# Cross-attention values, query projections, load order and score banks in a decoder layer

## The edit

Self-attention's prologue computes six halves of rotary items ahead of the first maximum (`AHEAD`), and no cross values. x and head 2's operands are loaded after head 0's shift is placed and no longer before the key stores. The context and the value weights are loaded again at the end of self-attention, and the 13 tiles of cross values are computed at every fourth maximum of the cross prologue. The last four query projections are computed before the cross maxima. In head 15 of each attention, scores from the 13th on use the four banks of the maxima ring as well, seven in all.

```diff
--- before.py
+++ after.py
@@ -66,6 +66,7 @@
 HALF = N // 2
 SUM_AT = 2
 LEAD = 5
+WIDE = 4 * (SUM_AT + 1)
 RING = 3
 PRING = 12
 XRING = CT * N // QB
@@ -475,7 +476,7 @@
         NVX = NXP // P
         beside_rope = 2 * (BESIDE - NOW)
         beside_keys = beside_rope + NPREP - BESIDE
-
+        AHEAD = 6
         EARLY = NPREP + 4
 
         def bank_of(i):
@@ -484,16 +485,16 @@
                 return B[2 * (i % 2)]
             return B[6 + i % 2] if i < EARLY else B[i % 2]
 
-        def queries_beside(n, at):
-
-            return [EARLY + (n - at) // 4] if at <= n < at + 16 and n % 4 == at % 4 else []
-
         def values_beside(n):
 
-            if n < beside_rope:
-                return []
-            first = (n - beside_rope) if n < beside_keys else beside_keys - beside_rope + 3 * (n - beside_keys)
-            return list(range(min(first, NVX), min(first + (1 if n < beside_keys else 3), NVX)))
+            return [n // 4] if n % 4 == 0 and n // 4 < NVX else []
+
+        def score_bank(plan, u, h, c):
+
+            if h < H - 1 or u < WIDE:
+                return S[(c * plan.nu + u) % SBANKS]
+            n = (u - WIDE) % (SBANKS + 2 * RSLOTS)
+            return R1[n] if n < 2 * RSLOTS else S[(c * plan.nu + WIDE + n - 2 * RSLOTS) % SBANKS]
 
         def head_steps(engine, body):
 
@@ -510,7 +511,7 @@
             sp.dma_start(cosS, cosT).then_inc(s_rope, 16)
             sp.dma_start(sinS, sinT).then_inc(s_rope, 16)
             sp.dma_start(CX[:, :, 0:NX], ctxT.rearrange("(k p) n -> p k n", p=P)).then_inc(s_c, 16)
-            for w, src in ((xwk, xwkT), (xwv, xwvT), (xwq, xwqT), (wp, wpT), (xwo, xwoT)):
+            for w, src in ((xwk, xwkT), (xwq, xwqT), (wp, wpT), (xwo, xwoT)):
                 sp.dma_start(w[:, :, :], src.rearrange("(k p) n -> p k n", p=P)).then_inc(s_c, 16)
             sp.dma_start(bpS[:, :], bp.partition_broadcast(P)).then_inc(s_m, 16)
             sp.dma_start(b1S[:, :], b1T).then_inc(s_m, 16)
@@ -590,12 +591,7 @@
                     store_parts(PREP1[NOW:BESIDE], NOW)
                     load_keys(1, 1)
                     load_queries(1, 1)
-                    sp.wait_ge(s_q, BESIDE)
-                    sp.dma_start(X[:, :, :], x.rearrange("(t p) c -> p t c", p=P)).then_inc(s_m, 16)
                     place_positions(RING - 1)
-                    sp.wait_ge(s_const, 16 * 2 * RING)
-                    load_keys(2, 2)
-                    load_queries(2, 2)
                     store_parts(PREP1[BESIDE:], BESIDE)
                 else:
                     for h in range(RING):
@@ -608,6 +604,12 @@
                         load_queries(h, h)
                     stored(NPREP + len(PREP2))
                 place_shift(0, 0)
+                if alibi:
+                    sp.wait_ge(s_const, 16 * 2 * RING)
+                    load_keys(2, 2)
+                    load_queries(2, 2)
+                    sp.wait_ge(s_q, BESIDE)
+                    sp.dma_start(X[:, :, :], x.rearrange("(t p) c -> p t c", p=P)).then_inc(s_m, 16)
 
                 def step(h, c, turn):
                     whole = isinstance(h, int)
@@ -630,6 +632,8 @@
             resident_at = {0: (0, 1, 2), H - 3: (3, 4, 5), H - 2: (6, 7)}
             attention_loads(SA, SELF, qD, kD)
 
+            sp.dma_start(CX[:, :, 0:NX], ctxT.rearrange("(k p) n -> p k n", p=P)).then_inc(s_c, 16)
+            sp.dma_start(xwv[:, :, :], xwvT.rearrange("(k p) n -> p k n", p=P)).then_inc(s_c, 16)
             sp.wait_ge(SA.scores, SELF.nu * H)
             sp.wait_ge(s_mask, 2)
             for r in range(RING):
@@ -775,7 +779,7 @@
                     for h in range(RING):
                         stage(h, h)
                     clear(RING - 1)
-                    pool.wait_ge(s_vs, TT + NVX)
+                    pool.wait_ge(s_prep, NPREP)
                     for piece in range(8):
                         table(1, 1, piece)
                     for i in range(3):
@@ -784,6 +788,7 @@
                         table(2, 2, piece)
                     pool.wait_ge(A.table, 8 * RING)
                 else:
+                    pool.wait_ge(s_vs, TT + NVX)
                     for h in range(RING):
                         stage(h, h)
                 head_steps(pool, step)
@@ -796,6 +801,7 @@
                     pool.tensor_scalar(QO[64 * g:64 * g + 1, r, :], base[64 * g:64 * g + 1, 0:HALF], 0.0, 1.0,
                                        ALU.mult, ALU.add).then_inc(s_qone, 1)
                     pool.wait_ge(s_qone, 2 * r + g + 1)
+            pool.memset(CX[:, :, NX:NXP], 0.0).then_inc(s_zero, 1)
             pool.wait_ge(SA.pv, SELF.nb * H)
             attention(XA, CROSS, VX)
 
@@ -908,14 +914,10 @@
                 elif n < beside_keys:
                     if n == beside_rope:
                         pe.wait_ge(s_prepfree, BESIDE)
-                        pe.wait_ge(s_c, 16 * 6)
+                        pe.wait_ge(s_c, 16 * 5)
                         pe.wait_ge(s_zero, 3)
                     i = BESIDE + n - beside_rope
                     prep(i, 0, (B[2 * (i % 2)],))
-                for t in values_beside(n):
-                    if t >= 2:
-                        pe.wait_ge(s_vs, TT + t - 1)
-                    v_proj(CX, xwv, 0, t, TT + t, (B[1], B[7])[t % 2])
 
             def attention(A, plan):
                 alibi = A is SA
@@ -962,9 +964,13 @@
 
                 def scores_bank(u, h, c):
 
-                    if not (isinstance(h, int) and h == 0 and u < SBANKS):
+                    if h == H - 1 and WIDE <= u < WIDE + 2 * RSLOTS:
+                        pe.wait_ge(A.freed, plan.ring_before(H))
+                    elif h == H - 1 and u >= WIDE:
+                        pe.wait_ge(A.exps, plan.nu * h + (u + 1 - SBANKS - 2 * RSLOTS))
+                    elif not (h == 0 and u < SBANKS):
                         pe.wait_ge(A.exps, plan.nu * h + (u + 1 - SBANKS))
-                    return S[(c * plan.nu + u) % SBANKS]
+                    return score_bank(plan, u, h, c)
 
                 def scores_unit(b, n, h, c):
 
@@ -1020,19 +1026,23 @@
                             next(beat)
 
                 pos = 0
+                if alibi:
+                    for n in range(AHEAD):
+                        beside_maxima(n)
                 for item in plan.prologue:
                     for _ in ring_item(item, pos, pos, -1, RING - 1):
                         pass
-                    if alibi and pos < plan.nm:
-                        beside_maxima(pos)
-                    for i in [] if alibi else queries_beside(pos, 2):
-                        prep(i, 0, (bank_of(i),))
+                    if alibi:
+                        beside_maxima(pos + AHEAD)
+                    for t in [] if alibi else values_beside(pos):
+                        if t >= 2:
+                            pe.wait_ge(s_vs, TT + t - 1)
+                        v_proj(CX, xwv, 0, t, TT + t, (B[2], B[7])[t % 2])
                     pos += 1
                 if alibi:
                     pe.wait_ge(s_lo, NPREP)
+                else:
                     pe.wait_ge(s_vs, TT + NVX)
-                else:
-                    pe.wait_ge(s_lo, NPREP + len(PREP2))
                 head_steps(pe, step)
                 for part in range(plan.vparts):
                     pv_batch(plan.nb - 1, H - 1, (H - 1) % RING, part)
@@ -1114,7 +1124,11 @@
             pe.wait_ge(s_k, 16 * 7)
             attention(SA, SELF)
             project_norm(0, SA, SELF, wp)
-            pe.wait_ge(s_lo, EARLY)
+            for i in range(EARLY, NPREP + len(PREP2)):
+                prep(i, 0, (bank_of(i),))
+            pe.wait_ge(s_c, 16 * 7)
+            pe.wait_ge(s_zero, 4)
+            pe.wait_ge(s_lo, NPREP + len(PREP2))
             pe.wait_ge(s_mrow, 16 * 2 * RING)
             pe.wait_ge(s_qone, 2 * RING)
             attention(XA, CROSS)
@@ -1222,13 +1236,7 @@
             prep(0, NOW)
             v_save(VA, TT, 0, B[4:6])
             prep(NOW, BESIDE)
-            saved = 0
-            for n in range(beside_rope, 2 * TT):
-                if n < beside_keys:
-                    prep(BESIDE + n - beside_rope, BESIDE + n - beside_rope + 1)
-                for t in values_beside(n):
-                    act.wait_ge(s_v, TT + t + 1)
-                    act.activation(VX[:, t, :], (B[1], B[7])[t % 2][:, 0:C], ACT.Copy).then_inc(s_vs, 1)
+            prep(BESIDE, NPREP)
 
             def attention(A, plan):
                 def save(h):
@@ -1247,8 +1255,7 @@
                             act.wait_ge(A.scores, plan.nu * h + (u + 1))
                         if u % 4 == 0 and not (first and u < PRING):
                             act.wait_ge(A.pv, plan.nb * h + (u // 4 - PRING // 4 + 1))
-                        act.activation(PT[(c * plan.nu + u) % PRING], S[(c * plan.nu + u) % SBANKS],
-                                       ACT.Exp).then_inc(A.exps, 1)
```

(15 more changed lines are left out.)

## The program it belongs to

```python
q = q * cos + _rotate_half(q) * sin
k = k * cos + _rotate_half(k) * sin
attn = jnp.einsum('bhqd,bhkd->bhqk', q, k) * SCALE + alibi
out = jnp.einsum('bhqk,bhkd->bhqd', softmax(attn), v) @ proj_w.T + proj_b
x = _layernorm(x + out)
...
q, k, v = split(x @ Wq.T), split(ctx @ Wk.T), split(ctx @ Wv.T)
scores = jnp.einsum('bhqd,bhkd->bhqk', q, k) / jnp.sqrt(jnp.float32(D_HEAD))
x = _layernorm(x + merge(softmax(scores) @ v) @ Wo.T)
...
x = _layernorm(x + moe(x))
```

## Baseline

| | |
|---|---|
| median of three runs | 1970.86 us (1969.94 to 1981.66) |
| profiled execution | 1990.41 us, span 1988.6 us |
| granted TensorE clock, mean | 0.93 |
| TensorE matmul busy | 1782.0 us, 90% |
| VectorE busy | 1388.6 us, 70% |
| ScalarE busy | 1176.5 us, 59% |
| prologue of self-attention, first maximum to first score | 74.4 to 216.8 us |
| last score block of self-attention | ends about 931 us |
| prologue of cross-attention | 982.9 to 1033.6 us |

### Its profile

One profiled execution on the slowest core, in us unless ns is written; L12 is line 12 of the kernel. 1 busy time (PEld: TensorE's weight loads), 2 busy tenths in 40 slices (PEclk: granted clock), 3 DMA queues, 4 the chain that ended last, 5 costly groups with the idle time before them and its releaser, 6 DMA issues.

```text
span 1988.6 us, 30263 instructions
## 1 busy us (share of the span) xinstructions
PE 1782.0 (90%) x10422; PEld 922.6 (46%) x10422; DVE 1388.6 (70%) x2786; ACT 1176.5 (59%) x2401; POOL 356.0 (18%) x576
## 2 busy tenths in 40 slices
PE   6774899999999999998699999999999885999993
PEld 3332333333333333333454444444444265999993
DVE  7452899999999999951599999999999044110113
ACT  1111477777777777775317877777787651333332
POOL 7101122234222222211000000000000002333331
PEclk9886799999999999997859999999999886999997
DMA  7132000010000000000212010101002123777773
GB/s 266 69 117 96 2 27 27 30 36 33 32 27 26 27 27 30 23 2 21 83 45 86 26 39 22 40 25 36 30 30 78 43 91 127 203 200 198 197 200 101
DMA packets 72608, 140.14 MB, mean 70 GB/s; under 512 B 14140, under 2 KB 47309, under 8 KB 70237
## 3 DMA queue, kind: packets, MB, share of 16 engines
q1 hardware_dynamic: 64746, 127.84, 19.3%
q0 software_dynamic: 7712, 10.37, 3.2%
HBM read 109.07 MB, written 28.45 MB: 69 GB/s over the span
## 4 chain that ended last, share of the span: by engine, by line
PE 71%; DVE 13%; ACT 6%; issue 4%; DMA 3%; SPq 2%; POOL 0%; POOLq 0%; ACTq 0%; DVEq 0%
PE banks L990 21%; PE banks L977 21%; PE banks L939 8%; PE banks L1174 7%; PE banks L1184 7%; PE banks L881 4%; ACT XT L1250 4%; DVE skip L1437 2%; DVE wset L1437 2%; DVE CM L1433 2%; ACT late L1250 2%; DVE CM L1428 1%; SPq L578 1%; PE banks L950 1%; DMA kxD<-parts 1%
## 5 line engine op out<-in xcount | busy, mean ns | idle before, releaser
L1250 ACT ACTIVATE XT<-banks 128x512 f32<-128x512 f32 x1240 | 658.7, 600 | 247.4 <-PE banks L977 191.7
L939 PE MATMUL banks<-oper 52*128 52x512 f32 (+1 forms) x2048 | 717.0, 443 | 41.2 <-DMA oper<-qD 14.0
L977 PE MATMUL banks<-oper 54*128 54x512 f32 x1856 | 692.1, 458 | 33.8 <-POOL oper L752 10.5
L977 PEld LDWEIGHTS banks<-oper 54*128 54x128 f32 x1856 | 309.6, 189 | 537.7 <-ACT XT L1250 312.6
L1428 DVE TENSOR_REDUCE CM<-banks 128x1 f32<-128x402 f32 x1024 | 512.6, 566 | 33.5 <-PE banks L939 22.1
L939 PEld LDWEIGHTS banks<-oper 52*128 52x128 f32 x2048 | 352.5, 192 | 150.8 <-DVE CM L1437 55.6
L1250 ACT ACTIVATE late<-banks 128x512 f32<-128x512 f32 x616 | 327.9, 600 | 93.5 <-PE banks L977 78.9
L990 PE MATMUL banks<-XT,VS 128*32 128x512 f32 x2480 | 340.2, 621 | 1.3 <-ACT XT L1250 0.7
L1329 ACT ACTIVATE HID<-banks,b1E 128x128 f32<-128x128 f32 x312 | 85.4, 382 | 182.7 <-DMA b1E<-in_b1T_dram 164.2
L1607 DVE TENSOR_TENSOR YB<-banks,b2E 128x256 f32<-128x256 f32 x39 | 16.6, 425 | 252.1 <-PE banks L1184 252.1
L990 PE MATMUL banks<-late,VS 128*32 128x512 f32 x1232 | 169.3, 622 | 0.3
(11 more groups left out here) (204 smaller groups left out, 1395.8 us busy)
## 6 DMA issues: line engine op xcount, KB each, us to landing
W<-in_w1T_dram SPq DMA_DIRECT2D x39, 1024.0 KB
oper<-kD SPq DMA_DIRECT2D x32, 256.0 KB
W2R<-in_w2T_dram SPq DMA_DIRECT2D x8, 1024.0 KB, 7.6
oper<-kxD SPq DMA_DIRECT2D x32, 208.0 KB
b2E<-in_b_dram SPq DMA_DIRECT2D x39, 128.0 KB
qD<-parts SPq DMA_DIRECT2D x8, 512.0 KB, 2.7
kD<-parts SPq DMA_DIRECT2D x8, 512.0 KB, 2.7
oper<-kD SPq DMA_DIRECT2D x32, 128.0 KB
```

Of the source, the lines that this page charges most:

```text
L939: mm = pe.matmul(slot[:, n * QB:n * QB + ch], QO[64 * g:64 * g + M_ROWS, c2, col:col + P], KO[64 * g:64 * g + M_ROWS, c2, k0:k0 + ch], sta ...
L977: pe.matmul(bank, KO[64 * g:64 * g + S_ROWS, c, b * P:(b + 1) * P], QO[64 * g:64 * g + S_ROWS, c, q0:q0 + QB], start=True, stop=True).then ...
L1250: act.activation(PT[(c * plan.nu + u) % PRING], S[(c * plan.nu + u) % SBANKS], ACT.Exp).then_inc(A.exps, 1)
```

## On the chip

The edit saved 2.5% of the run time.

The changed kernel takes 1925.38 us (median of four runs, 1921.28 to 1931.69) against 1976.26 us before (1969.94 to 2003.35): ratio 0.9754, with a 95% interval of 0.9711 to 0.9796. A run more than 1.5% above the fastest of its kernel counts as slow and is left out of comparisons: for the kernel before that is the one of 2003.35 us, which leaves a median of 1970.86 us and a gain of 45.5 us, and for the kernel with three banks put back, further down, the one of 1964.39 us. The profiled execution has a span of 1924.5 us against 1988.6.

The account below looks back on a forecast made before the run. The prediction took the 40.20 us stop in self-attention's prologue, behind late key stores, as dominant. Minus 42 there, minus 7 and plus 4 before cross-attention, minus 4 in the last heads: minus 49, so 1922 us (1902 to 1941, 8 in 10).

Parts of the forecast that it names:

- The stall: In self-attention's prologue, the 40 us wait on the cross key stores would shrink to an estimated 15: minus 25 us.
- Rotary items in the wait for the first operands: In self-attention's prologue, three rotary items, six positions of about 2.6 us, are free in a 15.09 us wait: minus 15.
- Values: Thirteen value projections leave self-attention's prologue, minus 2 us, and enter the cross prologue, not fitting at half clock, plus 4.
- Queries: Before cross-attention, queries move from among the maxima (0.86 against 0.48 us each) into the wait for operands: minus 7 us.
- The last heads: In the last heads, a key block takes 2.61 us, its exponentials about 2.4; over 29 blocks, minus 4 us.

## Review

### Why the prediction was right, with one step and two sizes wrong

The prediction was 1922 us, 49 us less than the kernel before; measured are 1925.38 us, 45.5 us less than its median of 1970.86 and 50.9 less than 1976.26, the median of all four of its runs. That the number came so close is in part luck, since the sum has errors that cancel: the rotary items and the queries were priced some 18 us too high, the last heads some 23 us too low by the traces (14 and 29 by the two runs below).

**The main cause.** Two parts carry the gain. First, the stores of the cross keys no longer queue behind the load of x and head 2's operands: with the old order put back alone the kernel took 1949.57 us instead of 1925.38, 24 us more. Second, seven score banks in the last heads: with three put back alone it took 1943.72 us, 18 us more. Put into the kernel before instead, the banks alone give 1962.84 us against 1996.26 in the same group of runs, 33 us less, and the load order on top of them 1929.94 us, another 33 us. So each part is worth 18 to 33 us, and everything else in the change about 5 us.

**The stall: right.** Predicted was that TensorE's idle time at the fourth key shrinks from 40.2 us to an estimated 15, because the first store would still stand behind head 1's loads; that was priced at minus 25. It is 15.87 us, and the store still takes 16.06 us to land (the median of the eight stores of cross keys is 2.5). The load order gave back 24 us in time where it was undone and 33 where it was put in alone, so minus 25 is at the low end. By the Trainium skill, "DMA: Bandwidth & Descriptors", section "Queues, rings and completion order", the descriptors on each DMA engine are consumed in ring order; the traces agree, with the first store landing 15.5 to 16.1 us after its issue behind one head's loads in five kernels, with these loads beginning anywhere from 109 to 153 us.

**Rotary items in the wait for the first operands: a wrong step.** They were put at minus 15 us, as free work in idle time. The last of them does end 13.8 us earlier. But with none of them computed ahead of the first maximum the kernel took 1927.58 us, only 2.2 us more. The step that failed was to carry a gain ahead of a stall through it: the maxima are spread between the projections, so finishing the projections earlier leaves 17 of the 32 maxima of head 0 after the stall instead of 11, and these ran mostly at half clock, two in about 2.69 us. Work restarts 13.5 us earlier with the rotary items ahead, and 3.5 of these are left when the maxima end. With minus 25, minus 15 and minus 2 for the values that left, the forecast for this prologue was 42 us; it gained 35.5.

**Values: 2 us gained in self-attention, as said, and about 5 given back.** The maxima of cross head 0 with the thirteen values among them took 36.7 us, without them 31.8; predicted was plus 4. With the values put back in self-attention alone the kernel took 1922.59 us: this part of the change is worth nothing or costs some 3 us.

**Queries: partly right.** Predicted was minus 7 in the cross prologue. The maxima without queries and values took 31.8 us against 37.8 before, so minus 6. What was missed is that TensorE now waits for all eight queries before the first maximum, and the high part of the last one waits for a store that stands behind head 0's loads. From the last saved sum to the first cross maximum it took 52.9 us after, but 48.6 with the queries left where they were (in the kernel with the two main parts alone). By these spans the part nets some 2 us; no run moved the queries alone.

**The last heads: the mechanism right as far as it went, the size far off.** They were put at minus 4 us, from 2.61 us a block against about 2.4 for its four exponentials, over 29 blocks. The working is off in itself: 29 blocks at 0.21 us are 6 us, and only the 23 blocks from the fourth on use the extra banks, which is 4.8. Measured are 27.6 us from trace to trace (11.2 and 16.4 in the two heads), and 18 to 33 us in the runs. Two things were missing. The 2.4 us are four times the 0.60 us of one exponential's record, but back to back ScalarE issues one about every 0.49 us, and with seven banks the blocks came every 2.18 us in self-attention and 1.91 in cross-attention. Where the clock stayed up, the banks gave 5.1 us in cross-attention (48.1 to 43.0). The rest is TensorE's clock: with three banks it fell to half, after which a block takes 4.07 us, in three of four last heads profiled, which took 59.4 to 84.3 us; with seven banks these heads took 53.5 and 43.0 us in all six kernels profiled. The prediction read the 2.61 us at full clock and left out the blocks of 4.07 us behind them in the same trace. That the clock has two levels, 1.2 and 2.4 GHz, and follows how busy TensorE was, is stated in the Trainium skill, "TensorE: Matmul & The Clock Gate", section "What's actually happening"; the granted clock of 0.50 and 1.00 in these heads agrees with the two levels.

**What stays open.** That the kernels with seven banks are faster is shown by the runs; why the clock holds in them isn't. The recorded busy share is no explanation: 39.00 of 45.55 us (86%) ahead of the fall in the kernel before, and 26.35 of 33.33 us (79%) where it held. With three banks put back it fell at 842 us, some 10 us ahead of where the changed kernel first uses the extra banks, so in instructions that both kernels share. The missing banks cannot have started that fall; whether the clock would have come back with seven isn't shown. Against chance alone speak the six kernels with seven banks, in whose traces it never fell in these heads, and each of which spreads by only 3 to 13 us over its runs. Part of the difference may be a shorter stretch in which it can fall, and that was not tested.

### What to carry to other kernels

When a small store gates the pipeline, look at what was issued ahead of it on the same queue, and put bulk loads that are needed late behind it. Work moved into idle time ahead of a stall is worth only what is left after the stall: count what then remains to be done behind it. For a stretch without filler work on TensorE, read its time with the clock row beside it, since more buffers can be worth far more than the wait they remove: here 33 us over two heads, against 5.1 in the one head that could be compared at full clock. And take the pace of an engine from a stretch in which it never pauses, not from the length of one record.

### What the runs showed of the hardware

- With a load of x (2 MB) right ahead, SyncE took 17.99 us to issue the next small load (17.70 in the kernel before), against 0.6 us without it. In both kernels the first landed store came 21 us after the next head's loads began.
- Kernels with three score banks in the last heads spread widely from run to run (1935.23 to 1964.39 us, and 1969.94 to 2005.65 before), those with seven by 3 to 13 us within a group. The clock of TensorE fell at 912 us in self-attention's last head before and at 842 with three banks put back; in cross-attention's last head it fell at 1572 us before, and with three banks put back not at all.
- After the stall of 16 us the maxima of self-attention's prologue run mostly at half clock up to the first score (granted 0.57 from 140 to 165 us, 0.50 from 165 to 180), although TensorE has little idle time there: a pair of matmuls takes 1.23 us instead of 0.66, about as long as VectorE needs for the reduction (1.22). With the cross values among them, as in the kernel that computes them here again, TensorE is back at full clock from about 139 to 156 us, and the maxima at the end of that stretch come every 1.14 us instead of 1.35. For 17 maxima the full clock would thus be worth an estimated 3.6 us at most.
